# Memory attention of a decoder: probabilities turned in 64-row tiles, token and memory keys in one matmul

## The edit

The memory keys move into the tile of the token keys, behind each chunk's 512 columns, so that one matmul of 256 columns scores a sequence's 128 token keys and the 128 memory keys by a strided access. The eight transposes of 128x128 of a slot become sixteen of 64 queries by 128 keys: queries 0 to 63 go to bank 4 and queries 64 to 127 to bank 5, in turns. Each copy to `ptS` takes one half of the queries of all eight blocks, and the two banks are released at the last pair of transposes.

```diff
-        r8_w1, kt_w2, qt = [sb_shared(n, E * F) for n in ("r8_w1", "kt_w2", "qt")]
+        r8_w1, qt = [sb_shared(n, E * F) for n in ("r8_w1", "qt")]
+        kt_w2 = sb_shared("kt_w2", 8 * (N + MEM))
...
-            mkT = sb1("mkT", [128, 8, MEM])
...
-            KT = kt_w2.rearrange("p (c n) -> p c n", n=N)
+            KT = kt_w2.rearrange("p (c n) -> p c n", n=N + MEM)
+            mkT = KT[:, :, N:N + MEM]
...
                         for cc in range(2):
                             for hh in range(2):
-                                bank = scores(s)[:, hh, :]
                                 part, c = slice(64 * hh, 64 * hh + 64), 2 * hq + cc
-                                q = QT[part, c, b * T:(b + 1) * T]
-                                nc.tensor.matmul(bank[:, cc * KEYS:cc * KEYS + T], q, KT[part, c, b * T:(b + 1) * T],
-                                                 start=True, stop=True)
-                                m = nc.tensor.matmul(bank[:, cc * KEYS + T:(cc + 1) * KEYS], q, mkT[part, c, :],
-                                                     start=True, stop=True)
+                                keys = KT[part, c, :].rearrange("p (m k) -> p m k", k=T)[:, b:GS + 1:GS - b, :]
+                                m = nc.tensor.matmul(scores(s)[:, hh, cc * KEYS:(cc + 1) * KEYS], QT[part, c, b * T:(b + 1) * T],
+                                                     keys, start=True, stop=True)
                         m.then_inc(S["b_s"], 1)
...
                         for kb in range(2):
                             for h in range(4):
-                                m = nc.tensor.transpose(P[:, 4 + kb, h * T:(h + 1) * T],
-                                                        pr[:, i % 3, h * KEYS + kb * T:h * KEYS + (kb + 1) * T],
-                                                        ident[:, :])
-                            m.then_inc(S["b_pt"], 1)
+                                k = 4 * kb + h
+                                for half in range(2):
+                                    part = slice(64 * half, 64 * half + 64)
+                                    m = nc.tensor.transpose(P[:, 4 + half, 64 * k:64 * k + 64],
+                                                            pr[part, i % 3, h * KEYS + kb * T:h * KEYS + (kb + 1) * T],
+                                                            ident[part, part])
+                                    if k == 7:
+                                        m.then_inc(S["b_pt"], 1)
...
-                        for kb in range(2):
-                            act.wait_ge(S["b_pt"], 2 * i + kb + 1)
-                            nc.scalar.copy(ptS[:, i % 2, kb * 512:(kb + 1) * 512], P[:, 4 + kb, :])\
-                              .then_inc(S["b_pts"], 1)
+                        for half in range(2):
+                            act.wait_ge(S["b_pt"], 2 * i + half + 1)
+                            nc.scalar.copy(ptS[:, i % 2, :].rearrange("p (k q) -> p k q", q=T)[:, :, 64 * half:64 * half + 64],
+                                           P[:, 4 + half, :].rearrange("p (k q) -> p k q", q=64)).then_inc(S["b_pts"], 1)
...
-                            nc.scalar.activation(KT[:, c, :], P[:, 3, :], ACT.Identity, bias=bqk[:, 1, c:c + 1])\
+                            nc.scalar.activation(KT[:, c, 0:N], P[:, 3, :], ACT.Identity, bias=bqk[:, 1, c:c + 1])\
```

More of the change, by code:

```diff
@@ L647, in sync_program @@
                             e0, e1 = half * E // 2, (half + 1) * E // 2
-                            sp.dma_start(units_of(kt_w2)[:, e0 * FC:e1 * FC, :],
+                            sp.dma_start(units_of(kt_w2[:, 0:E * F])[:, e0 * FC:e1 * FC, :],
                                          d["w2T"].rearrange("(u f) h -> f u h", f=128)[:, e0 * FC:e1 * FC, :])\
@@ L1349, in sb2 @@
                 return own.enter_context(nc.sbuf_tensor(name, shape, dt))
-            w1, w2, b1, b2 = r8_w1, kt_w2, mixing[:, 0:E * D], mixing[:, 8 * N:8 * N + E * D]
+            w1, w2, b1, b2 = r8_w1, kt_w2[:, 0:E * F], mixing[:, 0:E * D], mixing[:, 8 * N:8 * N + E * D]
             qS, kS, vD, xb, ya, yb, xnD, xTd, qkv, qkq, hn3 = homes
```

## The program it belongs to

```python
q = (queries @ wq_w + wq_b).reshape(B, S, H, DK).transpose(0, 2, 1, 3)
k_ext = concatenate([keys @ wk_w + wk_b, broadcast_to(mk, (B, MEM, H * DK))], axis=1)
v_ext = concatenate([values @ wv_w + wv_b, broadcast_to(mv, (B, MEM, H * DV))], axis=1)
scores = einsum('bhsd,bhtd->bhst', q, k) / sqrt(DK)       # S = 128 queries, T = 128 + 128 keys
attn = softmax(scores, axis=-1)
out = einsum('bhst,bhtd->bhsd', attn, v)
return out.transpose(0, 2, 1, 3).reshape(B, S, H * DV) @ wo_w + wo_b
```

## The kernel as it stood

| what | value |
|---|---|
| time, median of 3 runs (lowest to highest) | 1529.95 us (1528.6 to 1530.91) |
| the profiled execution's own time | 1531.66 us |
| its span in the profile | 1529.7 us |
| TensorE matmul busy | 1362.8 us, 89% |
| VectorE busy | 1148.0 us, 75% |
| ScalarE busy | 1099.5 us, 72% |
| GpSimd busy | 597.9 us, 39% |
| chain of waits: TensorE, VectorE | 65%, 24% |
| transposes (line 760), 1024 | 140.2 us busy, 280 ns each |
| scores, token keys (line 744), 1024 | 126.7 us busy, 309 ns each |
| scores, memory keys (line 746), 1024 | 113.9 us busy, 272 ns each |
| copies to `ptS` (line 934), 256 | 136.8 us busy, 586 ns each |

### Profiler output for the unedited kernel

The page is one execution under the profiler, slowest core; times in us unless marked ns, Lnnn a source line. Parts: engine busy times, 40 slices in busy tenths (PEclk is TensorE's granted clock), DMA queues, the critical chain, the costliest instruction groups (busy, mean ns, idle before and its releaser), DMA issues.

```text
span 1529.7 us, 42924 instructions
## 1 busy us (share of the span) xinstructions
PE 1362.8 (89%) x15465; PEld 1040.4 (68%) x15465; DVE 1148.0 (75%) x2779; ACT 1099.5 (72%) x2899; POOL 597.9 (39%) x679
## 2 busy tenths in 40 slices
PE   2258999999999999999997699979889999999995
PEld 0124777777777777777776699957667777777763
DVE  3899879898898989786655444457778888787765
ACT  1126998898898898899995366657667877767763
POOL 0002333344443524330202635346754755544552
PEclk9999999999999999999999799989999999999997
DMA  6644141321423231102011333240000110000000
GB/s 171 154 112 104 43 105 36 90 63 37 108 53 89 58 81 46 50 15 77 15 36 49 87 98 87 58 141 18 20 23 25 25 38 10 23 23 3 23 9 15
DMA packets 82317, 88.63 MB, mean 58 GB/s; under 512 B 15296, under 2 KB 71488, under 8 KB 77504
## 3 DMA queue, kind: packets, MB, share of 16 engines
q1 hardware_dynamic: 74496, 73.65, 18.7%
q0 software_dynamic: 4096, 8.40, 1.9%
q10 hardware_dynamic: 3520, 3.84, 0.8%
HBM read 64.89 MB, written 17.83 MB: 54 GB/s over the span
## 4 chain that ended last, share of the span: by engine, by line
PE 65%; DVE 24%; issue 5%; ACT 3%; DMA 2%; ACTq 1%; POOL 1%; SPq 0%; DVEq 0%; POOLq 0%
PE P L898 7%; PE P L760 7%; PE P L1985 6%; PE P L744 5%; PE P L1481 4%; PE P L1514 4%; PE P L880 3%; DVE xnE L2310 3%; PE P L746 3%; PE P L868 3%; DVE qS L2310 3%; PE P L857 3%; PE P L852 3%; PE P L2003 3%; PE P L1947 2%
## 5 line engine op out<-in xcount | busy, mean ns | idle before, releaser
L950 ACT ACTIVATE pr<-P,nm 128x256 f32<-128x256 f32 x512 | 237.7, 489 | 9.7 <-DVE nm L1122 9.7
L1122 DVE TENSOR_REDUCE nm<-P 128x4 f32<-128x1024 f32 x128 | 156.1, 1220 | 46.7 <-PE P L746 46.5
L2194 ACT ACTIVATE et<-P 128x1024 f32<-128x1024 f32 x128 | 131.2, 1025 | 59.2 <-PE P L1992 59.0
L352 POOL TENSOR_TENSOR rstd<-ve,mhalf 128x1 f32<-128x1 f32 (+2 forms) x81 | 75.5, 936 | 225.9 <-DVE ve L347 225.3
L934 ACT COPY ptS<-P 128x512 f32<-128x512 f32 x256 | 136.8, 586 | 31.2 <-PE P L760 30.7
L760 PE MATMUL P<-ident,pr 128*128 128x128 f32 x1024 | 140.2, 280 | 5.5 <-DVE xb L1088 3.0
L925 ACT ACTIVATE pr<-pr,ri 128x256 f32<-128x256 f32 x256 | 118.9, 523 | 27.9 <-DVE pr L1099 26.6
L744 PE MATMUL P<-kt_w,qt 64*128 64x128 f32 x1024 | 126.7, 309 | 2.9 <-ACT pr L950 2.7
L760 PEld LDWEIGHTS P<-ident,pr 128*128 128x128 f32 x1024 | 110.3, 141 | 21.9 <-issue 8.6
L1573 ACT ACTIVATE hT<-P,mixing 128x128 f32<-128x128 f32 x284 | 81.4, 369 | 60.5 <-PE P L1481 60.5
L664 POOL TENSOR_TENSOR kv_qk<-kv_qk,r_w 128x512 f32<-128x512 f32 x48 | 61.1, 1272 | 161.9 <-DVE pr L1099 115.7
(11 more groups left out here) (355 smaller groups left out, 3929.2 us busy)
## 6 DMA issues: line engine op xcount, KB each, us to landing
kv_qk<-scr_v SPq DMA_DIRECT2D x16, 1024.0 KB, 8.1
r_w<-scr_r SPq DMA_DIRECT2D x16, 1024.0 KB, 10.5
xt<-scr_xs SPq DMA_DIRECT2D x71, 64.0 KB, 1.8
scr_ys<-yt SPq DMA_DIRECT2D x71, 64.0 KB, 1.5
x<-in_x SPq DMA_DIRECT2D x8, 256.0 KB, 9.8
scr_v<-mixing SPq DMA_DIRECT2D x8, 256.0 KB, 2.0
scr_r<-mixing SPq DMA_DIRECT2D x8, 256.0 KB, 2.0
xb<-in_x SPq DMA_DIRECT2D x8, 256.0 KB, 4.3
```

Source lines behind the costliest of these rows:

```text
L950: e = nc.scalar.activation(pr[:, s % 3, h * KEYS:(h + 1) * KEYS], scores(s)[:, h // 2, (h % 2) * KEYS:(h % 2 + 1) * KEYS], ACT.Exp, bias=n ...
L1122: nc.vector.tensor_reduce(nm[:, s % 3, 0:4].rearrange("p (a h) -> p a h", a=2), scores(s).rearrange("p a (h k) -> p a h k", k=KEYS), AX.X, ...
L2194: nc.scalar.activation(et[:, u % 4, :, :, :], scoresT, ACT.Exp).then_inc(S["h_exp"], 1)
```

## Measured

The kernel now needs 2.3% less time.

| what | before | after |
|---|---|---|
| time, median of 4 runs each | 1530.3 us | 1494.59 us (1493.03 to 1496.22) |
| ratio, 95% interval | | 0.9769 (0.9752 to 0.9785) |
| the profiled execution's own time | 1531.66 us | 1494.69 us |
| its span | 1529.7 us | 1492.8 us |
| starts of the first and the last score matmul on token keys | 131.1 to 818.0 us, 686.9 | 129.5 to 782.1 us, 652.6 |

A forecast was written before the change was run, and what follows sets the result against it. The prediction took TensorE to bound the first phase: 0.51 us saved in each of 128 slots makes 65 us, of which 55%, 36 us, comes through, giving 1494 us, range 1470 to 1521.

The forecast's parts named there:

- TensorE bounds the phase: First phase, 128 slots: TensorE busy over 99 of 100 us; ScalarE has about 10 us of slack, VectorE 11, later 38.
- the row halves overlap in transposes as in scores: Transposes of each slot: sixteen of 64 columns run two at a time, about 0.51 us instead of 1.02.
- The way to the other side: Transposes: no overlap, sixteen weight loads at 0.106 us, 1.70 us a slot, 0.68 more, ending at 1617 us; slower: chance 0.08.
- The scores save nothing: Score matmuls of each slot: the same columns stream as before, in half as many instructions; no saving counted.
- The gap between the shapes only moves: TensorE, each slot: the drain between 64-row and 128-row shapes only moves behind the transposes; no time counted for it.
- ScalarE takes back almost half: First phase: ScalarE, busy about 90%, gives at most about 10%; 55% of 65 us comes through, 36 us.
- The release of bank 4: Copies into ptS: release comes no later, but the projection and value chunk reusing bank 4 will wait for the first copy.

## Afterwards

### Why the prediction held, and where its reasons did not

**TensorE bounds the phase, and the row halves overlap in transposes as in scores: right, but for the slots that VectorE fills; the overlap is the main cause.** Eight transposes of 128x128 took 1.02 us a slot and sixteen of 64x128 take 0.49; 0.51 was forecast. With both of a pair put on the same row half, and nothing else changed, they took 0.98 us and the kernel 1535.2 us, slower than before the change. The new transposes without the merged scores brought 27.1 us, of the 35.7 that both brought together. The Trainium skill, "TensorE: Matmul & The Clock Gate", Part 3, says that matmuls in different row groups run at the same time; this trace agrees, with 0.49 us against 0.98.

**The way to the other side, 0.106 us for each weight load: did not come.** The rival was that the halves do not overlap and that each load costs as much as before. Sixteen loads and transposes on one row half took 0.98 us together, 0.061 for one of each, so that a load of 128 columns on 64 rows costs at most that. The 0.106 us read before was the spacing of loads of 128 rows, between transposes of 128 columns; what share of it the loads were is not shown.

**The scores save nothing, since they stream the same columns: wrong.** Merging them alone took the scores from 1.19 to 1.06 us a slot and the kernel to 1519.58 us, 10.0 us less. The columns were the same, but equal columns had not taken equal time: the eight small matmuls lay on the chain in four pieces of two, of 0.43, 0.22, 0.32 and 0.22 us, and the prediction had read their rate off a piece of 0.22. Matmuls and weight loads are half as many now; which of the two saves is open.

**The gap between the shapes only moves: right, but the sum had no term for where it went.** The weights of the transposes are now loaded before the scores end, and the matmul behind them takes 1.05 us instead of 0.86. The Trainium skill, "TensorEngine Tiling (Array Packing)", Key Properties, says that a change of tiling mode drains TensorE; the trace agrees, with these 0.19 us. The 0.51 us a slot of the prediction was half of the old 1.02, with nothing for the gap at its new place. The 0.13 missed in the scores and this 0.19 nearly cancel, which is why 0.51 a slot, 65 us, stood close to the measured 0.47, 60 us: luck in part.

**ScalarE takes back almost half: the size was right, the engine wrong.** Forecast were 55% of 65 us, 36; measured are 34 of 60 within the phase, 57%. That the two shares agree is luck, as the engine that was to take it back did not. With half of ScalarE's copies of the turned probabilities left out, the kernel gained 3.2 us after the change and 3.2 before: it takes back nothing that can be told apart. In the last slots, where ScalarE is 98.4% busy (700 to 770 us) and on the chain without a break, it and TensorE need the same 4.5 us, and the whole saving arrived. The traces show the part lost where VectorE has most to do. In the eight slots of each group of sixteen around VectorE's normalisation of the recurrent layer's output, 0.34 us a group were saved, and in the other eight 3.66 of a possible 3.76. VectorE's own stretch over two of the former slots, from one addition of the output projection to another, ran from 411.06 to 422.89 us before and from 397.26 to 409.08 after: 11.8 us in both kernels; at its end TensorE waited for VectorE, 0.42 us before and 1.20 after. With half of VectorE's row maximum left out the kernel took 1484.74 us, 9.9 less. Of the four slots of a group that the change had not shortened, one then fell from 6.81 to 6.19 us and one from 5.60 to 5.21, and two stayed as they were. So VectorE's hold is shown for the slots that gave way. How much of the 9.9 us the kernel before would have gained by the same cut, and what holds the other 16 of the 26 us that did not arrive, is open. The prediction treated VectorE's 88% as slack spread evenly, where it has next to none in some slots and enough in the others.

**The release of bank 4: a wait, but not a cost.** The prediction held that the projection and the value chunk would wait for the first copy out of bank 4. TensorE's weight loads for the output projection waited 17.1 us for copies to `ptS` from 130 to 660 us, and 6.4 before; those for the value chunks 18.2, and 8.5 before. Copies of half the length cut that to 9.7 and 13.0 without moving the time by more than 3.2 us.

### What to carry to other kernels

Where transposes can be split over two row halves, in turns, try it: here, into two PSUM banks, the same sixteen took half of the time that they took on one half. If the work before them has the same shape, the gap between the shapes goes to the next change of shape, and belongs into the sum there. Before counting such a saving, list the length of each slot and which engine fills it: here the gain arrived nearly whole in eight slots of sixteen (3.66 of 3.76 us) and hardly in the others (0.34), whatever the averages of busy time said. An engine at 98% may still cost nothing, if the next one needs as long; only a run with less work on it tells.

### What was not expected of the hardware

In one place a wait was followed by a lower clock. In the kernel after, TensorE did nearly nothing from 580 to 582 us, waiting for VectorE, and the granted clock then fell from 1.00 (2.4 GHz) to 0.55 and 0.59, means over stretches that were in large part at the lower level of 1.2 GHz. Windows, and the chain at that place:

```profile
580.00:582.00 2.00, 0.17 (x5) 0.20 (x7) 1.83 (x7) 0.46 (x2) 0.38 (x1) 1.00 0.10 33
582.00:584.00 2.00, 2.00 (x18) 1.34 (x16) 2.00 (x4) 1.79 (x5) 1.26 (x1) 0.55 0.00 0
584.00:586.00 2.00, 2.00 (x3) 0.34 (x1) 1.72 (x3) 2.00 (x10) 0.00 (x0) 0.59 0.00 0
```

```profile
581.83 0.86 PE P L761 x16
582.70 2.00 PE P L854 x2
584.70 1.39 PE P L870 x2
```

The two projections took 2.00 and 1.39 us instead of the 1.05 and 0.86 of other slots, 1.5 us lost at one place. Such a wait alone does not decide it. The kernel before waited for VectorE nearly as long in one place (TensorE busy 0.31 of 2.00 us from 602 to 604), and the kernel with half of the row maximum waited 1.83 us up to 574.22, and the granted clock stayed at 1.00 behind both. What makes the difference is open.
